# Query, key, value and compression products: from three fp32r part products to one fp32 product, with own memory for the compression and fold weights

**Profile.** One profiled execution on the slowest core, in us unless ns is written; L12 is line 12 of the kernel. 1 busy time (PEld: TensorE's weight loads), 2 busy tenths in 40 slices (PEclk: granted clock), 3 DMA queues, 4 the chain that ended last, 5 costly groups with the idle time before them and its releaser, 6 DMA issues. The chain is left out here.

```text
span 941.0 us, 16754 instructions
## 1 busy us (share of the span) xinstructions
PE 886.6 (94%) x5078; PEld 759.8 (81%) x5078; DVE 662.9 (70%) x1256; ACT 574.0 (61%) x1565; POOL 562.4 (60%) x759
## 2 busy tenths in 40 slices
PE   8988888799999999998999999999799999999996
PEld 8977676678888888887888888888577788888885
DVE  3665468799998999999988999899656343332313
ACT  1555455678888888877888888886355424224221
POOL 0175001779999999998999999997234222222222
PEclk9799999899999999999999999999889999999999
DMA  8766668113125132241242322513070020010101
GB/s 284 265 213 225 215 232 282 32 38 132 57 66 168 55 126 65 77 155 46 73 139 66 132 59 66 175 61 123 12 302 1 1 89 1 30 61 1 46 0 47
DMA packets 64373, 99.19 MB, mean 105 GB/s; under 512 B 15920, under 2 KB 44080, under 8 KB 61360
## 3 DMA queue, kind: packets, MB, share of 16 engines
q1 hardware_dynamic: 52176, 70.55, 23.0%
q10 hardware_dynamic: 12128, 27.71, 8.3%
HBM read 80.55 MB, written 26.35 MB: 114 GB/s over the span
## 5 line engine op out<-in xcount | busy, mean ns | idle before, releaser
L1075 PE MATMUL banks<-fold,aoT 128*128 128x512 f32 x768 | 205.2, 403 | 2.2 <-DVE aoT L1311 2.2
L1902 POOL TENSOR_TENSOR gus<-arena,gus 128x512 fp32r<-128x512 f32 x43 | 65.1, 1514 | 178.4 <-ACT gus L1804 178.4
L1075 PEld LDWEIGHTS banks<-fold,aoT 128*128 128x128 f32 x768 | 136.6, 190 | 25.4 <-DVE aoT L1311 2.5
L1868 DVE SCALAR_TENSOR_TENSOR arena<-banks,sg,arena 128x512 f32<-128x512 f32 x44 | 33.1, 752 | 130.4 <-ACT arena L1799 130.4
L1799 ACT ACTIVATE arena<-banks,sg 128x512 f32<-128x512 f32 x44 | 30.4, 691 | 121.8 <-PE banks L1758 121.8
L1075 PE MATMUL banks<-k_st,qT 128*128 128x256 f32 (+6 forms) x768 | 104.2, 285 | 0.0
L1468 POOL TENSOR_TENSOR both<-pp,kons 64x512 fp32r<-64x512 f32 x64 | 104.1, 1626 | 0.2 <-ACT pp L1226 0.2
L1075 PEld LDWEIGHTS banks<-k_st,qT 128*128 128x128 f32 x768 | 93.4, 192 | 0.5 <-DVE qT L1356 0.5
L1758 PE MATMUL banks<-hT_even,w_hi 128*128 128x512 f32 x338 | 84.8, 403 | 5.9 <-issue 3.1
L1720 PE MATMUL banks<-w_hi,gus 128*128 128x512 f32 x352 | 87.1, 390 | 1.1 <-DVE gus L1873 1.1
L1758 PE MATMUL banks<-hT_odd,w_hi 128*128 128x512 f32 x352 | 83.8, 390 | 0.0
(11 more groups left out here) (202 smaller groups left out, 2060.4 us busy)
## 6 DMA issues: line engine op xcount, KB each, us to landing
arena<-in_wq_blocks ACTq DMA_DIRECT2D x8, 1056.0 KB, 4.7
wq_words<-in_wq_blocks ACTq DMA_DIRECT2D x8, 1056.0 KB, 7.6
w_lo<-wq_words SPq DMA_DIRECT2D x11, 768.0 KB, 9.1
go_raw<-in_w_go SPq DMA_DIRECT2D x16, 512.0 KB, 5.8
k_st<-k_parts SPq DMA_DIRECT2D x32, 192.0 KB, 2.8
arena<-in_L_attn_h SPq DMA_DIRECT2D x32, 128.0 KB, 3.8
comp_raw<-in_w_comp SPq DMA_DIRECT2D x16, 256.0 KB, 4.5
v_st<-v_parts SPq DMA_DIRECT2D x32, 128.0 KB, 2.1
```

What stands on the lines that cost most here:

```text
L1075: last = pe.matmul(out, lhs[a], rhs[b], start=start and q == 0 and u == 0, stop=stop and q == n - 1 and u == 2)
L1868: dve.scalar_tensor_tensor(gu[:, n % 2], GU[2 * (n % 2) + 1][:], sg[:, 1, h:h + 1], gu[:, n % 2], ALU.mult, ALU.mult).then_inc(gued, 1)
L1902: pool.tensor_tensor(gus[:, n % 2, 1], gu[:, n % 2], gus[:, n % 2, 0].bitcast(F32), ALU.subtract).then_inc(gu_lo, 1)
```

**Old kernel.**

| what | value |
|---|---|
| median of 3 runs | 939.07 us |
| the profiled execution's own time | 942.74 us |
| its span in the profile | 941.0 us |
| granted TensorE clock, mean | 0.977 |
| TensorE matmul (PE) busy | 886.6 us (94%) |
| TensorE weight load (PEld) busy | 759.8 us (81%) |
| VectorE (DVE) busy | 662.9 us (70%) |
| ScalarE (ACT) busy | 574.0 us (61%) |
| GpSimd (POOL) busy | 562.4 us (60%) |

**Computes.**

```python
mod = (silu(c) @ wmod)                       # 6 rows of 512 per batch; two of them scale and shift h
h = layernorm(x) * (1 + ca) + sa             # 2 x 1024 x 512
q = (h @ Wq_c @ Wq_up)                       # h @ Wq_c: touched (512 -> 128)
k_sw = rmsnorm(rope(h @ Wk)); v_sw = h @ Wv  # touched (512 -> 128 each)
ck = rmsnorm(h.reshape(b, t // 16, 16 * 512) @ W_comp)   # touched (8192 -> 128)
...                                          # window attention + compressed attention, sink
x = x + ga * ((ao @ Wg) @ Wo)                # Wg and Wo are folded into one weight ahead of attention
h = layernorm(x) * (1 + cb) + sb
x = x + gb * ffn(h)                          # ffn ends with a scale s_down
```

**Patch.**

- The hidden state `hT` is kept once, in fp32; its low part, the buffer `hfull` and the split weights `wqc`, `wkv` and `comp_w` go. The query, key, value and compression products are one fp32 matmul each instead of three fp32r ones.
- All 16 compression blocks have memory of their own and are loaded in 4 pieces; no ring, no waits for free buffers.
- `go_raw` and `go` (fold weights) lie beside the buffers of the front, so four raw blocks are loaded and two are split while the chunks still run.
- The products for the feed-forward's modulation (`columns`) move from the first chunks to behind the last; their loads come after the fold weights.
- The gate rows use two banks, and their VectorE work, the split of `Wq_up` and the multiply by s_down move ahead of the fold steps.

```diff
 def projection_buffers(sb, scope):
-    hT=([P, 2, KC, TILES, P], F32R), ... wqc, wkv, hfull, comp_raw=([P, RING, KC, D], F32), comp_w=(...)
+    under_fold = dict(hT=([P, KC, TILES, P], F32), comp_raw=([P, M, KC, D], F32))
...
 def sync(sp):
         load_x(1)
-        for n in range(2):
-            sp.dma_start(mod_cols[:, n], wmod[:, 3 + n]).then_inc(cols_in[n], 16)
+        for piece in range(PIECES_COMP // 2):
+            load_comp(piece)
         load_x(2)
         sp.wait_ge(mod_mm, 1)
-        for m in range(RING // 2):
-            load_comp(m)
+        for piece in range(PIECES_COMP // 2, PIECES_COMP):
+            load_comp(piece)
         load_x(3)
-        for m in range(RING // 2, RING):
-            load_comp(m)
+        for n in range(4):
+            load_go(sp, n)
+        for n in range(2):
+            sp.dma_start(mod_cols[:, n], wmod[:, 3 + n]).then_inc(cols_in, 16)
...
+        sp.wait_ge(v_stored, 2 * 16 * CHUNKS)
         sp.dma_start(raw_up[:], Wq_up).then_inc(late_in, 16)
...
 def scalar(act):
             for k in range(KC):
-                if c:
-                    act.wait_ge(h_lo, KC * (c - 1) + k + 1)
-                for out in (hT[:, 0, k, ...], hfull[:, k]):
-                    act.activation(out, bank[k][:], ACT.Identity, scale=..., bias=...).then_inc(h_hi, 1)
+                act.activation(hT[:, k, ...], bank[k][:], ACT.Identity, scale=..., bias=...).then_inc(h_done, 1)
...
+            if i == CHUNKS - 1:
+                go_high(0)
+                go_high(1)
...
 def vector(dve):
-        (splits of wqc and wkv; channels_low; comp)
+            if i == CHUNKS - 1:
+                go_low(0)
+                go_low(1)
+        go_low(2)
+        go_low(3)
+        dve.wait_ge(gate_out, 1)
+        dve.wait_ge(q_stored, 16 * CHUNKS)
+        gate_steps(dve, gates[:, 0], sign, mag, ga, gate_step)
+        key(CHUNKS - 1)
+        dve.wait_ge(up_hi, 1)
+        dve.tensor_tensor(wup[:, 1], raw_up[:], wup[:, 0].bitcast(F32), ALU.subtract).then_inc(up_lo, 1)
+        dve.wait_ge(gate_out, 2)
+        gate_steps(dve, gates[:, 1], sign, mag, row, row_step)
...
 def tensor(pe):
 query
-                for n, (a, b) in enumerate(((0, 0), (0, 1), (1, 0))):
-                    last = pe.matmul(bank[4][:], wqc[:, a, k], hT[:, b, k, ...], start=..., stop=...)
+                last = pe.matmul(bank[4][:], raw_qc[:, k], hT[:, k, ...], start=(k == 0), stop=(k == KC - 1))
 key_value
-                    for n, (a, b) in enumerate(((0, 0), (0, 1), (1, 0))):
-                        last = pe.matmul(bank[5 + t // 2][...], hT[:, a, k, c * CHUNK + t], wkv[:, b, k], ...)
+                    last = pe.matmul(bank[5 + t // 2][...], hT[:, k, c * CHUNK + t], raw_kv[:, k], ...)
...
         def comp(m):
-            if m < EARLY_SPLITS:
-                pe.wait_ge(comp_early, m + 1)
-            else:
-                pe.wait_ge(comp_lo, m - EARLY_SPLITS + 1)
+            pe.wait_ge(comp_in[m // PER_PIECE], 16)
             for k in range(KC):
-                pe.matmul(bank[0][:, 0:2 * P]..., comp_w[:, m % SPLITS, 0, k], halves[:, :, k, :, at], ...)
-                last = pe.matmul(bank[0][:, 0:P], comp_w[:, m % SPLITS, 1, k], halves[:, 0, k, :, at], ...)
+                last = pe.matmul(bank[0][:, 0:P]..., comp_raw[:, m, k], halves[:, k, :, m * PER:(m + 1) * PER], ...)
...
+        pe.wait_ge(h_done, KC * CHUNKS)
+        pe.wait_ge(cols_in, 2 * 16)
+        for n in range(2):
+            columns(n, mod_cols[:, n]).then_inc(cols_mm, 1)
         pe.wait_ge(rows_done, 1)
         for m in range(M):
             comp(m)
```

More of the change, by code:

```diff
@@ L250, in projection_buffers @@
-        ckq=([P, BATCH, 2, NB], F32R))
+        kr=([P, CHUNK], F32), kw_col=([P, 1], F32), qw_col=([P, 1], F32), kqw=([P, 1], F32), kw_row=([P, D], F32),
+        ck_raw=([P, P], F32), ck_sq=([P, P], F32), ck_nd=([P, D], F32), ck_dup=([P, BATCH, 2, NB], F32), cs1=([P, 2], F32),
+        ck_pad=([P, BATCH, 2, P], F32R), ckT=([P, BATCH * NB], F32), ckq=([P, BATCH, 2, NB], F32R))
     made = {}
[L252 to L256, removed]
+    for part in (under_fold, under_wup, under_ga, beside_go, under_raw_up, beyond):
+        for name, (shape, dt) in part.items():
+            made[name] = sb(scope, name, shape, dt)
@@ L281, in front_programs @@
     x_even, x_odd = sem("x_even"), sem("x_odd")
-    comp_in = [sem(f"comp_in{r}") for r in range(RING)]
+    comp_in = [sem(f"comp_in{r}") for r in range(PIECES_COMP)]
     ring_in = [sem(f"ring_in{r}") for r in range(4)]
[L284 to L288, removed]
+    shift_in, scale_in, cols_in = map(sem, ("shift_in", "scale_in", "cols_in"))
+    zeroed, csil_done, mod_mm, mod_done = map(sem, ("zeroed", "csil_done", "mod_mm", "mod_done"))
+    sink_steps, stats_done, var_done, rstd_done, z_done, hT_mm, h_done = map(sem, (
+        "sink_steps", "stats_done", "var_done", "rstd_done", "z_done", "hT_mm", "h_done"))
     qc_mm, kv_mm, v_copied, k_sq, k_sum, k_rs, k_scaled, k_rope1, k_rope, kT_mm = map(sem, (
@@ L493, in scalar @@
                 store_key(i - 2, (i - 2) // (CHUNKS // BATCH))
+            if i == CHUNKS - 1:
+                go_high(0)
+                go_high(1)
         def gate_row(n):
             act.wait_ge(gate_mm, n + 1)
[L497 to L516, removed]
+            act.activation(gates[:, n], bank[GATE_BANK[n]][:], ACT.Copy).then_inc(gate_out, 1)
+        act.wait_ge(cols_mm, 2)
+        act.activation(modT2[:, 0:KC], bank[1][:, 0:2 * KC].rearrange("p (k b) -> p k b", b=BATCH), ACT.Copy
+                       ).then_inc(cols_done, 1)
+        act.activation(modT2[:, KC:2 * KC], bank[1][:, 2 * KC:4 * KC].rearrange("p (k b) -> p k b", b=BATCH),
+                       ACT.Identity, bias=1.0).then_inc(cols_done, 1)
+        go_high(2)
+        go_high(3)
+        gate_row(0)
+        key(CHUNKS - 1)
+        store_key(CHUNKS - 1, BATCH - 1)
+        act.wait_ge(late_in, 16)
+        act.activation(wup[:, 0], raw_up[:], ACT.Copy).then_inc(up_hi, 1)
+        gate_row(1)
+        act.wait_ge(comp_mm, 1)
         act.activation(ck_raw[:], bank[0][:, 0:P], ACT.Copy).then_inc(ck_act, 1)
@@ L609, in vector @@
         dve.tensor_scalar(sink_e[:], sinkb[:], SINK_LIMIT, None, ALU.min).then_inc(sink_steps, 1)
-        for i in range(CHUNKS + 1):
-            if i + 1 < CHUNKS:
-                normal(i + 1)
-            if i < CHUNKS:
-                channels_low(i)
-            if i >= 1:
-                query_key_value(i - 1, (i - 1) // (CHUNKS // BATCH))
-            if i >= 2:
-                key(i - 2)
-        def comp(m):
-            dve.wait_ge(comp_hi, m - EARLY_SPLITS + 1)
-            dve.tensor_tensor(comp_w[:, m % SPLITS, 1], comp_raw[:, m % RING], comp_w[:, m % SPLITS, 0].bitcast(F32),
-                              ALU.subtract).then_inc(comp_lo, 1)
         def go_low(n):
@@ L634, in fold_low @@
                                   ALU.subtract).then_inc(f_lo, 1)
-        for m in range(EARLY_SPLITS, M):
-            comp(m)
-            if m == LAST_KEY + 3:
-                key(CHUNKS - 1)
-            if m >= M - 4:
-                go_low(m - M + 4)
-        dve.wait_ge(ck_act, 1)
-        dve.tensor_tensor(ck_raw[:], ck_raw[:], bank[0][:, P:2 * P], ALU.add).then_inc(ck_sum, 1)
+        for i in range(CHUNKS + 1):
+            if i + 1 < CHUNKS:
+                normal(i + 1)
+            if i >= 1:
+                query_key_value(i - 1, (i - 1) // (CHUNKS // BATCH))
+            if i >= 2:
+                key(i - 2)
+            if i == CHUNKS - 1:
[6 more added lines that the diff above has]
+        gate_steps(dve, gates[:, 0], sign, mag, ga, gate_step)
+        key(CHUNKS - 1)
+        dve.wait_ge(up_hi, 1)
+        dve.tensor_tensor(wup[:, 1], raw_up[:], wup[:, 0].bitcast(F32), ALU.subtract).then_inc(up_lo, 1)
+        dve.wait_ge(gate_out, 2)
+        gate_steps(dve, gates[:, 1], sign, mag, row, row_step)
+        dve.wait_ge(small_in, 16 * 6)
+        for b in range(BATCH):
+            last = dve.tensor_tensor(row[:, b], row[:, b], sdrow[:], ALU.mult)
+        last.then_inc(sd_done, 1)
         dve.wait_ge(ck_pool, 2)
@@ L657, in vector @@
             go_low(n)
-            if n == 5:
-                dve.wait_ge(up_hi, 1)
-                dve.tensor_tensor(wup[:, 1], raw_up[:], wup[:, 0].bitcast(F32), ALU.subtract).then_inc(up_lo, 1)
-            elif n == 6:
-                dve.wait_ge(gate_out, 1)
-                gate_steps(dve, gates[:, 0], sign, mag, ga, gate_step)
-            elif n == 10:
-                dve.wait_ge(gate_out, 2)
-                gate_steps(dve, gates[:, 1], sign, mag, row, row_step)
-            elif n == 11:
-                dve.wait_ge(late_in, 32)
-                for b in range(BATCH):
-                    last = dve.tensor_tensor(row[:, b], row[:, b], sdrow, ALU.mult)
-                last.then_inc(sd_done, 1)
             if n % 4 == 3:
@@ L754, in query @@
             for k in range(KC):
```

(39 more changed lines are left out.)

130 lines of the change are left out of this document (37 added, 93 removed).

**After the run.** The kernel needs nearly the same time, 0.49% less.

The changed kernel takes 937.30 us, the median of 12 runs (932.69 to 939.89); the kernel before, run beside it, takes 939.56 us (12 runs, 937.74 to 944.48). The ratio is 0.9951, with a 95% interval of 0.9933 to 0.9969. A second set of runs of the same kernel gave 0.9962 (0.9940 to 0.9983). It is faster by 0.4 to 0.5%, some 4 us, where 8 were forecast. The two medians alone lie only 2.3 us apart; the interval of the first ratio is 2.9 to 6.3 us.

What follows compares the result with a forecast made beforehand. TensorE (94% busy) was taken to bound the kernel nearly everywhere; fold starting 4 us earlier and 4 us more in the fold sum to 8 us, 939.1 to 931 us, range 925 to 939.

Steps and rivals of the forecast that it cites:

- The prices of the whole-fp32 products: Query, key and value products in the chunks: query 3.64 us (+0.6), key and value 7.3 us (+1.4), 2 us more per chunk.
- The compression: Compression stretch before the fold: 14.5 to 18 us of products; with gate rows and last key 23 to 26, against 30.1.
- The columns products: Modulation products moved from the early chunks to behind the last chunk: they come back there at about 7.3 us.
- where the forecast had put it: Start of the fold, after the compression: near 112 us instead of 115.7, 4 us earlier.
- the 23 of the sum: Low end of the 23 to 26 us for compression products, two gate rows (7.3) and the last key (0.6).
- The chunks: Front of the kernel: from 42.3 us, three chunks at about 13 us each end near 81.5, against 85.3.
- The wait for the tokens of chunk 2: Chunk 2 stays bound by tokens coming at 34.8 us; its transposes can't start before about 42.3, against 47.0.
- The fold: Fold stage: the wait of 2.25 us and two like it go as VectorE work moves ahead, 4 us more gained.
- The named danger: Front: whole-fp32 products halve the clock for some 25 us, costing 12 us and ending at 943 us; chance of slower 0.09.

Runs made afterwards that it cites:

- an early slot: Changed kernel with both columns products 128 wide, the first put behind chunk 0's key and value product, its weights loaded earlier: 933.07 us, ratio 0.9891.

**Why the direction was right and the size twice too large.**

**The cause of the gain.** The change made the kernel about 4 us faster (937.30 against 939.56 us, ratio 0.9951, 0.9933 to 0.9969) by taking waits and other engines' work off TensorE's path ahead of attention; the products became dearer in sum. By the traces it gained 2.2 us in the four chunks of 512 tokens, 6.9 us in the compression and 6.0 us in the fold (Wg and Wo multiplied into one weight); it paid 10.4 us for the feed-forward's modulation products (the columns products: a weight matrix times two vectors), which it moved behind the chunks. The fp32 form was never run without the moves of VectorE's work and of the columns products, so what it gives alone stays open, as does what made up the gain in the chunks.

**The prices of the whole-fp32 products** were forecast from the gate row, which was one already (0.455 us an entry of 512 columns): 3.64 us for the query product and 7.3 for key and value. They measured 3.60 and 7.07, against 3.02 and 5.92 as three fp32r products. That step held: the new form costs TensorE 1.7 us more per chunk. With half of these products left out, 21 us of work, the time fell by 2 to 3 us only: waits for other engines and a clock of 0.51 in one stretch took the rest. So cheaper products there would have given little.

**The compression** was forecast at 23 to 26 us and took 23.2, against 30.0. Of the 6.9 us, 4.0 are TensorE's waits for the low parts of the weights (five waits in the trace of before, up to 2.2 us), all gone. About 2 us are in the entries: from start to start two fp32 entries take 0.224 us at full clock (56 of them 6.26 us) where the two fp32r entries that they replace took 0.25, over 64 pairs. Where the last 1 us went wasn't tried. The stage reached the low end of its range although its first 32 entries ran 1.7 us long at a lowered clock. The Trainium skill ("TensorE: Matmul & The Clock Gate", LDWEIGHTS) gives a weight load of P columns as P / 1.2 ns, by which 128 columns are an estimated 107 ns. The trace agrees at full clock: an entry with a load of 128 weight columns cost 0.114 us with 128 columns streamed and 0.113 with 2.

**The columns products are the term that was mis-sized.** The forecast gave them 7.3 us, their cost at full clock. They took 10.52 us, at a granted clock of 0.66 between its levels of 1.2 and 2.4 GHz, and the 32 compression entries behind them took 5.39 us instead of 3.73. Made 128 columns wide, with the same weights and as many entries, they took 7.31 us at a clock of 1.00, the entries behind them 3.73, and the kernel took 931.68 us (0.9894 of before). So the fall of the clock under these narrow products cost 4.9 us, and 3.3 us against a second profile of the changed kernel, in which they took 8.56 us and the entries behind them 5.72. With it gone, fold would have started at about 112 us (113.18, less the 1.05 us by which that run's columns began later), which is where the forecast had put it; that it fits so well is luck in part, since the chunks ended 2 us later than forecast and the compression at full clock takes 1.5 us less than the 23 of the sum. The signs were in the trace of before: the same narrow products stood there ahead of a query product that took 5.16 us instead of 3.02, at a clock of 0.54. The forecast took only their full-clock price, 3.63 us for 32 entries. The rows of the kernel before, TensorE's timeline and then the window behind the first narrow products:

```profile
24.71 4.65 PE L788 MATMUL banks<-csil,mod_cols 128*128 128x2 f32 x32 [0.41 <-DMA mod_cols<-in_w_mod]
29.47 5.16 PE L757 MATMUL banks<-hT,wqc 128*128 128x512 f32 x12
...
29.40:34.50 5.10, 5.03 (x13) 4.00 (x14) 1.74 (x3) 1.98 (x3) 0.00 (x0) 0.54 1.06 367
```

With the same products made wide in the kernel before, that query product took 3.18 us (and the kernel 0.9979 of its time, 0.9956 to 1.0002). The Trainium skill ("TensorE: Matmul & The Clock Gate", Part 1) says that the clock is set by how busy the engine has been. Here the profile shows TensorE busy for all 10.5 us of the stretch, and the clock fell all the same; the busy share of the profile did not tell it.

**The chunks** were forecast to end at 81.5 us and ended at 83.5. The wait for the tokens of chunk 2 was foreseen (transposes at 42.3; measured 42.62, and these ran 1.6 us long at a lowered clock, which the forecast had not; in three runs that let TensorE idle 0.4 to 1.4 us ahead of them instead of 4.05, they took 1.97 us instead of 3.57). What was missed besides is a new wait. The change loads more in the same time, the DMA share stands at 1.03 from 42.6 to 56.8 us, and ScalarE waits 6.9 us for the query store and 3.2 us for the value store, since each has one buffer; TensorE lost 1.70 us behind that. The runs show how steep this is. With tokens put ahead of weights, ScalarE waited 11.2 us, TensorE 8.7, and the kernel took 948.10 us, slower than before the change. With 4 MB of loads held back the wait moved to a later chunk (8.8 us in the trace of one of the slower executions). With second buffers for one chunk ScalarE waited for no store and the chunks ended 2 us earlier by the trace; the kernel took 935.98 us (0.9944, 0.9924 to 0.9963), which the times alone don't tell from the changed kernel beside it (938.24 us, 0.9962).

**The fold** gained 6.0 us where 4 were forecast. Putting the gate work, the split of the query weight and the s_down multiply back between the steps made the stage 4.8 us longer (41.6 against 36.8 us) and the kernel 944.23 us, 1.0023 of the time before. So this move of VectorE's work is worth as much as the whole net gain. Whether it would be with the weight splits still on VectorE wasn't tested, nor the other 1.2 us.

**The named danger** was a clock at half for 25 us of the front because of the fp32 products. It did not come from them: the chunks from 56.8 to 83.5 us ran at 1.00. The largest loss of clock came from the small products that were moved.

**What to carry to other kernels.**

Look at what small products do to the clock of those behind them before giving them a stretch of their own: widening the moving operand cost nothing here and gave 3.3 to 4.9 us back. The kernel already did it for its first modulation products. When a change fills the DMA queues, look for output buffers that are used again one step later. In four kernels with a load moved forward, held back, reordered or issued from another queue, ScalarE still waited 6 to 11 us for a value store, and a second buffer, not another order, ended it: on top of the wide products, an early slot worth nothing alone and buffers worth 2 us gave 6 to 7.5 us together. And split a mixed change by stage before crediting its title: putting VectorE's work back into the fold cost as much as the whole change had gained.

**What the runs showed of the hardware.**

- The granted clock fell to 0.66 under products that stream 2 columns each, back to back and shown as 100% busy, and stayed at 1.00 with 128 columns each and the same weight loads. A second profile of the same kernel showed 0.77 over the same stretch (83.5 to 94 us) with the narrow products.
- Runs of one and the same kernel scatter with the mean granted clock: the twelve of the changed kernel went from 932.7 us at 0.986 to 939.9 us at 0.977. A difference of 4 us between two kernels needs many runs, or the stages of two traces. From the first query of attention on, where no experiment changed anything, the fourteen profiles took 778.0 to 783.6 us; the fold stage took 36.8 us in each of the eleven profiles of changed kernels that kept its order.
- The statistics on eight token loads of 128 KB started at 35.47 us with 2 MB of weights queued ahead of them, at 36.22 us with none, and at 35.68 us with half of them issued from a second queue; that is 10.2, 10.2 and 10.1 us after their first issue (at 25.23, 26.03 and 25.59 us, when their buffer was free), and 11.0 us in a second profile of the first kernel. Neither the order nor the number of queues moved them.
- One and the same store of 512 KB took 14.9 us from issue to landing in one kernel and 21.9 us in the one with more loads issued just ahead of it, the DMA share being about 1.0 in both.
- With 21 us of TensorE work left out the clock fell as well, to 0.51 in one stretch of 13 us, where TensorE was busy for 7.84 us, a product of 16 entries took 6.20 us and one of 32 at full clock takes 7.07.
- Sixteen transposes took 3.57 us behind an idle time of 4.05 us, and 1.97 us behind idle times of 0.36, 0.74 and 1.42 us.
